# Deeper chunks in a gated linear recurrence, expert weights turned in the router, and TensorE's attention loop written in line

### What is the reference?

```
retention = 1 - sigmoid(Lambda_raw)
step:  state = retention * state + Gamma * (v_t outer k_t)
       y_t   = (W_static + state) @ q_t
g     = gelu(x @ gate_w1 + b1);  alpha = sigmoid(g @ gate_w2 + b2)
y     = alpha * y_softmax + (1 - alpha) * y_stp;  x += y @ out_w + out_b
```

```
out = sum_e gate[t, e] * (silu(x @ Wg_e^T) * (x @ Wu_e^T)) @ Wd_e^T  +  shared(x)
```

### What was edited?

It has four parts.

1. The mix stage works on 512 columns, two sequences at once: 8 groups of 8 steps, 64 steps in all. The recurrence takes its factor from a tile `keep` (the retention of every row spread over 512 columns, with a zero at the first token of each sequence, so that the state starts anew). Rings are six deep and TensorE's sum lags five steps. VectorE runs the scan of step g and then the read of step g-1. Gamma is folded into `select`, W_static becomes a matmul of its own (`wstat`) per group, out_b is added to all of X once, both sigmoids come from ScalarE, and every Gelu runs ahead of the loop. All loops are flat Python loops. The weights come in 36 DMAs, issued by SP in the first norm stage (`MixWeights.fetch`), and are held until the mix stage; VectorE instead of GpSimd builds `select`.
2. Expert weights are loaded in six DMAs at the head of the router stage, turned there by TensorE while VectorE chooses, and copied by ScalarE. The tile `pick` is built there too. The experts stage is one flat loop over chunks and stacks, in which the down matmul always stands behind the gate and up matmuls of the next stack, the next chunk's included.
3. The plain feed-forward's weights are loaded in three DMAs in the gate stage, two stages ahead.
4. In the cross-attention TensorE's loop over the 64 units is written in line. The other engines keep theirs.

```diff
-                over_fours(pe, UNITS, unit)
+                for n in range(UNITS):
+                    unit(n, n % LOADS, n // LOADS)
...
+                sp.dma_start(dst[:, :], src).then_inc(self.fetched, 16)
+            for i in range(HD):
+                for dst, src in [(self.lam, t["L0_attn_Lambda_raw"]), (self.gamma, t["L0_attn_Gamma"]),
+                                 (self.static, t["L0_attn_W_static"])]:
+                    sp.dma_start(dst[:, i:i + 1], src[:, i, :].unsqueeze(2)).then_inc(self.fetched, 16)
...
+    C = 512
+    GROUPS = NT // C
+    STEPS = GROUPS * HD
+    PER = C // P
+    RING = 6
+    LAG = RING - 1
...
+                for g in range(STEPS):
+                    n, i = divmod(g, HD)
+                    pool.wait_ge(v_ready, g + 1)
+                    if i == 0:
+                        pool.wait_ge(k_ready, n + 1)
+                    if g >= RING:
+                        pool.wait_ge(state_ready, g - RING + 1)
+                    pool.tensor_tensor(hebb[:, g % RING, :], vB[:, g % RING, :], kT[:, n % 2, :], ALU.mult
+                                       ).then_inc(hebb_ready, 1)
 
...
+                def project_v(g):
+                    n, i = divmod(g, HD)
+                    if g >= 2:
+                        pe.wait_ge(v_ready, g - 1)
+                    pe.matmul(vp[:, g % 2, :], wve[:, i, :], chunk(XT, n), start=True, stop=True).then_inc(v_projected, 1)
+
...
+                            pe.wait_ge(stp_ready, n - 1)
+                        pe.matmul(yp[:, n % 2, :], wstat[:, :], qT[:, n % 2, :], start=True, stop=False)
+                    pe.wait_ge(read_ready, g + 1)
+                    pe.matmul(yp[:, n % 2, :], select[:, i, :], read[:, g % RING, :], start=False, stop=(i == HD - 1)
+                              ).then_inc(summed, 1)
+
...
+                pe.wait_ge(mw.fetched, LOADS)
+                for n in range(GROUPS):
+                    if n >= 2:
+                        pe.wait_ge(g_ready, n - 1)
+                    pe.matmul(yp[0:D // 2, n % 2, :], gw1[:, :], chunk(XT, n), start=True, stop=True
+                              ).then_inc(g_projected, 1)
+                project_qk(0)
+                pe.wait_ge(prepared, 2)
+                for g in range(STEPS + LAG):
+                    n, i = divmod(g, HD)
+                    if g < STEPS:
+                        project_v(g)
+                    if g == LAG:
+                        pe.wait_ge(g_ready, GROUPS)
+                        pe.wait_ge(picked, 2 * HD)
+                    if g >= LAG:
+                        plasticity_sum(g - LAG)
+                    if n < GROUPS and i == 3:
+                        project_alpha(n)
+                    if i == 5 and n + 1 < GROUPS:
+                        project_qk(n + 1)
+                    if n < GROUPS and i == 7:
+                        turn_soft(n)
+                        if n >= 1:
+                            project_out(n - 1)
+                project_out(GROUPS - 1)
...
+                    act.activation(gT[:, n, :], yp[0:D // 2, n % 2, :], ACT.Gelu, bias=gb1[:, 0:1]).then_inc(g_ready, 1)
+                act.activation(leak[:, :], lam[:, :], ACT.Sigmoid).then_inc(lam_squashed, 1)
...
+                dve.tensor_tensor(X[:, :, :], X[:, :, :], bo[:, :].unsqueeze(1).to_broadcast([P, TILES, D]),
+                                  ALU.add).then_inc(biased, 1)
...
+                dve.tensor_copy(keep[:, :, :], retain[:, :].unsqueeze(2).to_broadcast([P, HD, C])).then_inc(kept, 1)
...
+                for i in range(HD):
+                    dve.tensor_scalar(select[:, i, i:P:HD], same[:, i:P:HD], gamma[:, i:i + 1], None, ALU.mult
+                                      ).then_inc(picked, 1)
+                    dve.tensor_scalar(wstat[:, i:P:HD], same[:, i:P:HD], static[:, i:i + 1], None, ALU.mult
+                                      ).then_inc(picked, 1)
...
+                    dve.tensor_tensor_scan(state[:, g % RING, :], keep[:, i, :], hebb[:, g % RING, :], 0.0,
+                                           ALU.mult, ALU.add).then_inc(state_ready, 1)
...
+                    dve.tensor_tensor(read[:, g % RING, :], state[:, g % RING, :], qT[:, n % 2, :], ALU.mult
+                                      ).then_inc(read_ready, 1)
...
                     dve.tensor_tensor(soft[:, u, :], tp[:, :, :].rearrange("p s t -> p (s t)"), alpha[:, u, :],
-                                      ALU.mult).then_inc(mix_step, 1)
...
                     dve.wait_ge(summed, (n + 1) * HD)
...
+                    dve.tensor_tensor(stp[:, u, :], yp[:, u, :], beta[:, u, :], ALU.mult).then_inc(stp_ready, 1)
...
+                    dve.tensor_tensor(xs, op[:, :, :], xs, ALU.add).then_inc(added, 1)
+
+                for g in range(STEPS):
+                    n, i = divmod(g, HD)
+                    scan(g)
+                    if g >= 1:
+                        read_out(g - 1)
+                    if n >= 1 and i == 4:
+                        blend(n - 1)
+                    if n >= 2 and i == 1:
+                        add_out(n - 2)
+                read_out(STEPS - 1)
+                add_out(GROUPS - 2)
+                blend(GROUPS - 1)
+                add_out(GROUPS - 1)
...
+                for m, lo, hi, source in sources:
+                    sp.dma_start(nat[:, m, lo:hi, :].rearrange("p s (e i) -> p (s e) i", i=source.shape[2]),
+                                 source).then_inc(fetched, 16)
...
+                pool.memset(pick[:, :, :], 0.0).then_inc(pick_built, 1)
...
+                pe.wait_ge(fetched, 16 * len(sources))
+                for i in range(NW):
+                    q = i // 4
+                    if i % 4 == 0 and q >= 2:
+                        pe.wait_ge(e_copied, q - 1)
+                    m, s = divmod(i, S)
+                    ins = pe.transpose(wp[:, q % 2, (i % 4) * P:(i % 4 + 1) * P], nat[:, m, s, :], ident[:, :])
+                    if i % 4 == 3 or i == NW - 1:
+                        ins.then_inc(e_turned, 1)
                 pe.wait_ge(w_ready, 1)
...
+                for q in range(-(-NW // 4)):
+                    m = min(4, NW - 4 * q)
+                    act.wait_ge(e_turned, q + 1)
+                    act.activation(wT[:, :, :, :].rearrange("p m s f -> p (m s f)")[:, q * 512:q * 512 + m * P],
+                                   wp[:, q % 2, 0:m * P], ACT.Copy).then_inc(e_copied, 1)
...
+                    pe.wait_ge(fetched, 16 * fetches)
+                for k in range(STEPS):
+                    n, s = divmod(k, S)
+                    gate_up(k)
+                    if s == 2 and n >= 1:
+                        turn_out(n - 1)
+                    if k >= 1:
+                        down(k - 1)
+                down(STEPS - 1)
                 turn_out(CHUNKS - 1)
...
+        alone = lambda a: a.unsqueeze(1)
+        sources = [(0, 0, PAIRS, stacked(t["L0_ffn_expert_gate"])), (1, 0, PAIRS, stacked(t["L0_ffn_expert_up"])),
+                   (2, 0, PAIRS, t["L0_ffn_expert_down"].rearrange("e h i -> h e i")),
...
+                for m, source in [(0, t["L1_attn_w_ff1"].rearrange("h (s f) -> h s f", f=P)),
+                                  (1, t["L1_attn_w_ff3"].rearrange("h (s f) -> h s f", f=P)),
+                                  (2, t["L1_attn_w_ff2"].rearrange("(s f) h -> f s h", f=P))]:
+                    sp.dma_start(ff[:, m, :, :], source).then_inc(ff_fetched, 16)
                 over_pairs(sp, TILES, unit)
...
+            experts_stage(nc, "de", X, XNT, ident, None, ff, None, fetched=ff_fetched, fetches=3)
...
+        with nc.sbuf_tensor("XT", [P, NT], F32) as XT, Stage(nc, "mw") as ws:
+            mw = MixWeights(nc, ws, t)
+            norm_stage(nc, "n0", X, XT, ident, fetch=mw.fetch)
```

More of the change, by code:

```diff
@@ L1878, in router_scores, with router_stage @@
     return ins
-def router_stage(nc, name, XT, ident, gate_w, E, GS, gate_bias=None):
+def router_stage(nc, name, XT, ident, gate_w, E, GS, wT, sources, pick, per, gate_bias=None):
     GROUPS, TOP, SCALING = 4, 8, 2.5
@@ L2186, in turn_out, with down @@
+                def down(k):
+                    n, s = divmod(k, S)
+                    if s == 0 and n >= 1:
+                        pe.wait_ge(oT_ready, n)
+                    pe.wait_ge(hid_ready, k + 1)
+                    pe.matmul(op[:, :], wT[:, 2, s, :], hid[:, k % 2, :], start=(s == 0), stop=(s == S - 1)
+                              ).then_inc(downed, 1)
                 def turn_out(n):
                     pe.wait_ge(oT_ready, n + 1)
-                    if not early(n, 1):
+                    if n >= 1:
@@ L2263, in _ @@
-                over(dve, CHUNKS, chunk)
+                for k in range(STEPS):
+                    n, s = divmod(k, S)
+                    dve.wait_ge(sg_ready, k + 1)
+                    dve.wait_ge(u_ready, k + 1)
+                    if k >= 2:
+                        dve.wait_ge(hid_ready, k - 1)
```

(12 more changed lines are left out.)

555 lines of the change are left out of this document (249 added, 306 removed).

### What did one profiled run look like?

How to read it: one execution, slowest core, us unless ns; L and a number is a source line. 1 busy time by engine, 2 the same in 40 slices (tenths; PEclk the granted TensorE clock), 3 DMA queues, 4 the chain that set the end, 5 groups by cost and what they waited for, 6 DMA issues and landing times. The chain is left out here.

```text
span 6880.8 us, 138736 instructions
## 1 busy us (share of the span) xinstructions
PE 5450.3 (79%) x46679; PEld 2943.8 (43%) x46679; DVE 4755.6 (69%) x8810; ACT 3102.1 (45%) x4684; POOL 2124.6 (31%) x2727
## 2 busy tenths in 40 slices
PE   3686657688888846978498999996567799999659
PEld 2343335222222223434356888885535233333234
DVE  5464675899999954456656777763555899999644
ACT  0233434477777722224433444442224577777512
POOL 0100325577777730004026555541306000000000
PEclk6898978799999978989796888886778899999879
DMA  2220007222222210002243443431108222222100
GB/s 63 47 45 16 6 14 258 68 58 58 59 59 59 57 32 20 0 0 106 103 143 113 115 119 114 121 98 63 56 16 270 62 64 64 65 65 64 53 12 12
DMA packets 747524, 484.29 MB, mean 70 GB/s; under 512 B 516504, under 2 KB 682240, under 8 KB 741568
## 3 DMA queue, kind: packets, MB, share of 16 engines
q1 hardware_dynamic: 747200, 480.04, 24.5%
HBM read 282.34 MB, written 196.37 MB: 70 GB/s over the span
## 5 line engine op out<-in xcount | busy, mean ns | idle before, releaser
L1504 ACT ACTIVATE c0a_raised<-c0a_sb 128x1024 f32<-128x1024 f32 (+1 forms) x832 | 836.3, 1025 | 317.3 <-PE c0a_sb L1316 313.0
L1269 POOL TENSOR_SCALAR c0a_prob<-c0a_raised 128x1024 f32<-128x1024 f32 (+1 forms) x832 | 864.7, 1039 | 366.7 <-ACT c0a_raised L1504 335.7
L1504 ACT ACTIVATE c1a_prob<-c1a_sb 128x1024 f32<-128x1024 f32 (+1 forms) x832 | 828.5, 1029 | 206.6 <-PE c1a_sb L1316 202.9
L1392 DVE TENSOR_REDUCE c1a_pmax<-c1a_sa 128x2 f32<-128x802 f32 (+1 forms) x704 | 698.2, 992 | 68.2 <-PE c1a_sa L1284 64.2
L1392 DVE TENSOR_REDUCE c0a_pmax<-c0a_sa 128x2 f32<-128x802 f32 (+1 forms) x704 | 697.1, 990 | 55.2 <-PE c0a_sa L1284 51.1
L1284 PE MATMUL c0a_sa<-c0a_K,c0a_Q 48*128 48x401 bf16 (+1 forms) x2048 | 471.8, 349 | 181.7 <-DVE c0a_pmax L1392 107.7
L1284 PE MATMUL c1a_sa<-c1a_K,c1a_Q 48*128 48x401 bf16 (+1 forms) x2048 | 466.2, 346 | 103.9 <-DVE c1a_pmax L1392 49.1
L1335 PE MATMUL c0a_pv<-c0a_prob,c0a_V 128*9 128x256 f32 x6656 | 524.9, 386 | 4.7 <-POOL c0a_prob L1269 4.1
L1335 PE MATMUL c1a_pv<-c1a_prob,c1a_V 128*9 128x256 f32 x6656 | 519.4, 383 | 0.7 <-issue 0.5
L1284 PEld LDWEIGHTS c0a_sa<-c0a_K,c0a_Q 48*128 48x128 bf16 x2048 | 129.1, 93 | 667.7 <-DVE c0a_pmax L1392 340.4
L3020 PE MATMUL dd_lb<-dd_src 64*128 64x128 f32 (+1 forms) x3584 | 357.2, 345 | 38.9 <-DVE dd_AB L3211 15.7
(11 more groups left out here) (606 smaller groups left out, 11199.4 us busy)
## 6 DMA issues: line engine op xcount, KB each, us to landing
dd_src<-unit_in SPq DMA_DIRECT2D x32, 1024.0 KB, 7.8
k_ctx<-c0k_parts SPq DMA_DIRECT2D x16, 1200.8 KB, 6.1
c0a_K<-k_ctx SPq DMA_DIRECT2D x128, 150.1 KB
k_ctx<-c1k_parts SPq DMA_DIRECT2D x16, 1200.8 KB, 5.9
c1a_K<-k_ctx SPq DMA_DIRECT2D x128, 150.1 KB
unit_in<-ds_raw SPq DMA_DIRECT2D x32, 512.0 KB, 2.6
unit_v<-ds_vs SPq DMA_DIRECT2D x32, 512.0 KB, 2.6
unit_in<-dp_res SPq DMA_DIRECT2D x32, 512.0 KB, 2.9
```

Of the source, the lines that this page charges most:

```text
L1269: pool.tensor_scalar(prob[0:r, in_ring(v, c), :, :, :], raised[0:r, in_ring(v, c), :, :, :], 1.0, math.exp(-FLOOR), ALU.min, ALU.max).then ...
L1392: dve.tensor_reduce(pmax[:, u, :, 2 * pr + s, k], sa2[:, :, 0:w], AX.X, ALU.max).then_inc(a_reduced, 1)
L1504: act.activation(dst[0:r, in_ring(v, c), :, :, :], sb_[0:r, in_both(v, c), :, :, :], ACT.Exp).then_inc(b_exp, 1)
```

### What were the times without the change?

| | us |
|---|---|
| median of three runs | 6885.89 (6875.44 to 6894.77) |
| the profiled execution | 6882.64 |
| its span, first to last instruction | 6880.8 |
| TensorE busy | 5450.3 (79%) |
| VectorE busy | 4755.6 (69%) |
| ScalarE busy | 3102.1 (45%) |
| GpSimd busy | 2124.6 (31%) |
| mean granted TensorE clock, share of full speed | 0.874 |

### What happened to the run time?

New time over old: 0.9664, so faster.

The changed kernel takes 6654.53 us (median of four runs, 6646.65 to 6666.03) against 6880.78 of the kernel before in the same comparison: a ratio of 0.9664, 95% interval 0.9651 to 0.9677. The forecast was 6646. The profiled execution of after has a span of 6650.4, 230.4 less than before.

The account below looks back on a forecast made before the run. The mix stage was taken as bound by a chain of waits, the experts loop by TensorE. Savings 162 + 40 + 25 + 11 + 5 - 1 - 2 = 240 from 6882.6 gave 6643, forecast 6646 as median; range 6600 to 6700.

Parts of the forecast that it names:

- The experts: Experts stages f0e and f1e: opening gone and no waits at chunk ends save 40 us and 25 us.
- the feed-forward: Plain feed-forward: earlier weights and no chunk-end waits save 11 us, less 1 us for delayed row loads.
- The rival of late weights: Routers: weights land 15 us later than worked out and delay the router's tail; kernel 6661, chance 8%.
- The mix stage: Mix stage: 19 opening + 178 loop + 4 tail = 201 us against 363.1, so 162 less.
- The opening: Mix stage before its first scan: 35.8 us falls to 19, between 12 and 28.
- the contention term: Mix loop: VectorE and GpSimd slow each other; a step's 3.01 us of work takes 77% of that, 2.32.
- The loop with its tail: Mix stage: eight groups of 22.3 us make a loop of 178, between 150 and 222, plus a tail of 4.
- Gaps: Mix loop: VectorE's gaps of 0.04 us, taking a step without contention to 1.98 us.
- the strict-turns rival: Mix loop: VectorE and GpSimd never run together, so the loop is 222 us, not 178; kernel 6690, chance 17%.
- eight groups of 37: Mix loop rival: TensorE's clock falls to half speed, loop 290 us, only 50 saved; kernel 6755, chance 7%.
- Attention: Cross-attention: TensorE's loop in line saves its loop entries, at most 10 us, taken as 5.
- the code risk: Cross-attention rival: supplying in-line code costs TensorE 3 us per unit; kernel slower at 6980, chance 3%.

Follow-up runs that it names:

- Experiment 4: Changed kernel with the sixteen small operations building select and wstat placed before VectorE's wait for Lambda's sigmoid: mix stage 213.1 against 215.1, kernel 6655.56 us.
- experiments 6 and 11: 6: changed kernel, read takes q from PSUM, one sum bank: 6684.03 us. 11: likewise, two sum banks, small operations first, Gelus beside first steps: 6629.95 us.
- Experiment 5: Changed kernel with the mix stage's group end as before the change (all eight sums, output projection and blend there): mix stage 271.4 against 215.1, kernel 6718.23 us.
- experiment 1: Changed kernel with its mix stage back at 256 columns (16 groups of 8 steps), order kept: mix stage 222.7 against 215.1, kernel 6661.36 us.
- experiment 10: Kernel before the change with only TensorE's attention loop written in line: 6890.92 against 6888.75 us, ratio 0.9999.

### Why was the prediction right?

**The sum.** 6643 for a profiled execution, 6652 measured. The experts (40, 25) and the feed-forward (10) came within 2 us each, by the steps as written: opening gone, first pair at 2.04 (1.10 in the feed-forward), no wait at chunk ends. The routers grew by 1.0 and 0.8, which was forecast as nothing. The rival of late weights is refuted by 23.9 us of idleness left in the first router.

**The mix stage, 12 us too optimistic, and partly right by luck.** The opening was taken at 19 and measures 23.2: 8.5 us of it are sixteen small operations that I had priced as short, and that GpSimd's first products held up. Experiment 4 shows that this was not the opening's own loss: it is the contention term, met at another place.

The loop with its tail is 178 + 4 in the forecast and measures 189.8, when the last 2.2 us before the next stage are left out, as they were in the forecast's 363.1. That is 8 too few, but two of its terms were off by much more, in opposite directions:

- Contention. At 77% of strict turns a step has 2.32 us of work where its own is 1.90, which is 27 us in 64 steps. Measured, the durations of VectorE's 160 operations from the first scan on add up to 195.2. Without waits they are 64 scans, 64 reads and 32 others, 78 + 42 + 22 = 142. The waits are 53, twice the term.
- Gaps. The forecast put 0.04 behind each scan and read, 5 us in all. Measured, there is no gap: an operation starts before the record of the one ahead ends, and VectorE is busy 183.6 where the durations add up to 195.2. That is 11.6 less in place of 5 more.

The 77% was read from one pair of scans. I read contention as a slowdown of both engines, and it is not one: the earlier trace rows already had scans at 0.68 and at 1.1 to 1.2. It is a wait for about a whole operation. Six of GpSimd's 64 products run ahead of the first scan and lengthen six small operations, and beside the other 58 there are 53 long scans and reads: 59 long operations and 59.5 us of waiting for 64 products. So the mechanism of the strict-turns rival, which got 17%, is nearly what happened, and its price of 222 was too high. With the starts as they are in the timeline, 1.72 from scan to scan without a wait, 1.05 for each product and 2.6 for the four others, strict turns are 24.7 per group and 198 for the loop; groups are 23.0 to 24.6 apart after the first.

The Trainium skill's rule ("SBUF — State Buffer", section "Who interferes with whom") names the right mechanism, the second operation blocked for the whole of the first, and it also says that one with at most one SBUF input goes free outside the fast modes. The runs agree with both: 59 long operations for 64 products, and a read of at most 742 ns with q in PSUM (experiments 6 and 11). Why five products more have no long operation of their own is not shown.

Two of the rivals' prices were added up wrongly, which changes neither the forecast nor its range: eight groups of 37 are a loop of 296 and not 290, and the gain without the attention is 235 and not 245.

**Why the old loop was slow.** I had named the drain at a sequence's end and did not price it on its own; the sum went by the new loop's engine times. Experiment 5 prices it at 7.6 us at 512 columns, and the 8.0 per sequence of experiment 1 is of that size. Had VectorE's new busy time been the whole story, the narrow kernel would have lost 40 to 50. So the forecast's number was right for the wide kernel, and a reader would have taken from it the wrong lesson on width.

**Attention.** 5 forecast, 10.9 measured, and alone it is nothing (experiment 10). Of the 10.9, steady units explain 0.17 per four units in the first and 0.08 in the second, 3.6. Of the rest, 3.3 is in the first unit of the second loop (20.07 before, 16.77 after), which took 19.90 in experiment 10, in line too. The same in-line code took 1244.6 to 1250.6 in the first stage over the changed kernel and eight of the experiments, so the rest is not to be told from the change between one profile and another. What I had wrong is the sign of the code risk: I gave 3% to a case in which in-line code costs TensorE its supply, and the runs show the loop to be the one in danger. With the program grown by the other three parts, its code would have come to lie where it cost 70 us.

**Bounds of the forecast that failed.** I wrote that I would be wrong if a router grew, and both did, by 1.0 and 0.8 of 77 and 78 us. I also wrote that a stage which the change does not touch should not move by more than 3. The softmax attention moved by 4.4 and c1k by 6.2, and over all these kernels, with one profile of each, c1k's own work took from 151.0 to 165.4 us. In after the granted clock of that stretch is 0.86 where it was 0.90:

```profile
5177.60:5335.60 158.00, 120.41 (x752) 93.17 (x752) 76.36 (x129) 76.35 (x97) 105.06 (x36) 0.90 0.86 286
```

```profile
4970.40:5134.60 164.20, 125.85 (x752) 97.20 (x752) 76.35 (x129) 76.46 (x97) 105.02 (x36) 0.86 0.82 275
```

(the windows of before, then of after: VectorE's 76.4 and GpSimd's 105.0 are the same, TensorE's time grew by 5.4). Only TensorE's clock differs. What sets it there stays open, and so does the softmax attention's 4.4: its clock is 0.93 in both, and no engine's busy time grew.

### What carries over to other kernels?

A loop in which no engine is full may be drained at its ends: try the end's work a few steps into the next turn before you widen anything. Read a duration that has two values as a wait and not as a slower engine, and count an operation on GpSimd that makes VectorE wait as VectorE's own; moving it there, or one input of its neighbours to PSUM, can win. Durations in a row can overlap: take the distance of their starts, or two errors may hide each other in a sum. After an edit that shifts code, look at the code queue of hot loops, since a loop that fetches nothing and one that fetches everything in each turn may differ in nothing but where they begin.

### What was not expected of the hardware?

- A loop of TensorE of some 96 KB of code (an estimate from 1.5 pieces of 16 KB per unit) fetched 2 pieces in 800 us or 99, by a shift of about 8 KB, and lost 5.2 us per turn in the second case: 3.3 of them waiting, and behind one such wait the granted clock was 0.79 for 10 us. Code in line streamed in at 1.5 pieces per unit without a measurable cost.
- Operations on 16 columns with one SBUF input and a scalar per partition, from SBUF too, took 1.31 us beside GpSimd's products and 0.23 without (both as the profile records them).
- On a scan or a read the wait was mostly about 1.05 us or nothing, and the total of the waits kept almost the same when the operations around were moved (59.5 and 58.6 us; experiment 4 won 2.0 of 8.5).
